# Token weights and residual moved into the expert tiles, and a rearranged final norm

### What is the reference?

```python
# x: [6250, 256] after the graph layer; y = layernorm(x)
topk_vals, topk_idx = top_k(y @ gate_w + gate_b, 2)        # 2 of 16 experts for each token
topk_w = softmax(topk_vals)
h = relu(einsum(y, w1) + b1)                               # 256 -> 512 for each expert
expert_out = einsum(h, w2) + b2                            # 512 -> 256
moe = sum(topk_w * expert_out[chosen])                     # two results for each token
z = y + moe
out = x + (z - mean(z)) / sqrt(var(z) + eps) * gamma + beta
```

### Which lines change?

The router's two weights of each token are stored as two more columns of `y_table`, so that a gathered row brings y and both weights. `side_of` tells whether a row is the first or the second result of its token; a second result drops its y. VectorE forms (result + b2) * weight + y in each expert tile, so that the two stored results of a token add up to y + moe. Behind the experts SP issues all loads of both halves at once, into room for all 53 tiles (five semaphores, one for two batches). VectorE adds the halves with one instruction for a batch and takes the statistics, ScalarE norms tile by tile, POOL multiplies by gamma with one instruction for a batch, and VectorE adds the residual with one. SP issues the stores behind the loads. The batch sizes change too. Apart from this, the load of `fdp` in the graph layer reports to the semaphore of the load ahead of it, and VectorE waits for both where TensorE waited for the one.

```diff
-        y_table = dram("y_table", [TT * TP, D])
+        y_table = dram("y_table", [TT * TP, D + 2])
...
+        tok = [routing(D + 2) for b in range(TKB)]
+        side_of = routing(2 * MT).rearrange("p (k i) -> p k i", k=2)
+        weight_rows = routing(2 * TT).rearrange("p (t k) -> p t k", k=2)
+        tok_weight = [routing(2) for b in range(2)]
...
-        got = [[part(3584 * b + 1792 * k, TB, D) for k in range(2)] for b in range(GR)]
-
-        sizes = (2, 5, 7, 7, 7, 7, 7, 7, 4)
-        assert sum(sizes) == TT and max(sizes) <= TB
+        got = [at_mem(k * TT * D, TT, D) for k in range(2)]
+
+        sizes = (2, 4, 6, 6, 7, 7, 7, 7, 7)
+        assert sum(sizes) == TT
...
-                    act.dma_start(fdp[q][0:TP, :], d16_table[bass.ds(i * TP, TP), :]).then_inc(fd_loaded[q], 16)
+                    act.dma_start(fdp[q][0:TP, :], d16_table[bass.ds(i * TP, TP), :]).then_inc(rel_loaded[q], 16)
...
-                        pe.wait_ge(fd_loaded[q], n(2) * 16 + 16)
...
-                    dve.wait_ge(rel_loaded[q], turns * 16 + 16)
+                    dve.wait_ge(rel_loaded[q], turns * 32 + 32)
...
+            sp.wait_ge(weights_known, 1)
+            sp.dma_start(y_table[:, D:D + 2].rearrange("(t p) d -> p t d", p=TP), weight_rows[0:TP, :, :]).then_inc(y_stored, 16)
...
+            for b in range(ER):
+                sp.wait_ge(eout_stored[b], 16 * (MT // ER))
+            for c, (a, z) in enumerate(last_batches):
+                full = min(z, TT - 1)
+                for h in range(2):
+                    at = RB + h * TT * TP
+                    sp.dma_start(got[h][0:TP, a:full, :],
+                                 results[at + a * TP:at + full * TP, :].rearrange("(t p) d -> p t d", p=TP)).then_inc(out_gathered[c // 2], 16)
+                    if z == TT:
+                        sp.dma_start(got[h][0:TLAST, full, :], results[at + full * TP:at + N, :]).then_inc(out_gathered[c // 2], 16)
             for c, (a, z) in enumerate(last_batches):
                 sp.wait_ge(out_ready, c + 1)
-                full = min(z, TT - 1) - a
-                sp.dma_start(out[a * TP:(a + full) * TP, :].rearrange("(t p) d -> p t d", p=TP),
-                             got[c % GR][0][0:TP, 0:full, :]).then_inc(out_stored[c % GR], 16)
+                full = min(z, TT - 1)
+                sp.dma_start(out[a * TP:full * TP, :].rearrange("(t p) d -> p t d", p=TP),
+                             got[0][0:TP, a:full, :]).then_inc(out_stored, 16)
                 if z == TT:
-                    sp.dma_start(out[(TT - 1) * TP:N, :], got[c % GR][0][0:TLAST, full, :]).then_inc(out_stored[c % GR], 16)
-            for b in range(GR):
-                stores = len(sizes[b::GR]) + ((len(sizes) - 1) % GR == b)
-                sp.wait_ge(out_stored[b], 16 * stores)
+                    sp.dma_start(out[full * TP:N, :], got[0][0:TLAST, full, :]).then_inc(out_stored, 16)
+            sp.wait_ge(out_stored, 16 * (len(sizes) + 1))
...
-            for b in range(ER):
-                pool.wait_ge(eout_stored[b], 16 * (MT // ER))
             for c, (a, z) in enumerate(last_batches):
-                b = c % GR
-                if c >= GR:
-                    pool.wait_ge(out_stored[b], 16 * (c // GR))
-                full = min(z, TT - 1) - a
-                for h in range(2):
-                    at = RB + (h * TT + a) * TP
-                    pool.dma_start(got[b][h][0:TP, 0:full, :],
-                                   results[at:at + full * TP, :].rearrange("(t p) d -> p t d", p=TP)).then_inc(out_gathered[b], 16)
-                    if z == TT:
-                        at += full * TP
-                        pool.dma_start(got[b][h][0:TLAST, full, :], results[at:at + TLAST, :]).then_inc(out_gathered[b], 16)
+                pool.wait_ge(out_normed, c + 1)
+                pool.tensor_tensor(got[1][0:TP, a:z, :], got[0][0:TP, a:z, :],
+                                   gamma_sb[0:TP, :].unsqueeze(1).to_broadcast([TP, z - a, D]), ALU.mult).then_inc(out_scaled, 1)
...
-            for c, (a, z) in enumerate(last_batches):
-                act.wait_ge(y_var, c + 1)
-                act.activation(sd[0:TP, a:z], mv[0:TP, a:z, 1], ACT.Sqrt,
-                               bias=epsc[0:TP, 0:1]).then_inc(y_sd_ready, 1)
+            for c in range(len(sizes) + 1):
+                if c < len(sizes):
+                    a, z = last_batches[c]
+                    act.wait_ge(y_var, c + 1)
+                    act.activation(sd[0:TP, a:z], mv[0:TP, a:z, 1], ACT.Sqrt,
+                                   bias=epsc[0:TP, 0:1]).then_inc(y_sd_ready, 1)
+                if c:
+                    act.wait_ge(y_moves_ready, c + 1)
+                    for t in range(*last_batches[c - 1]):
+                        ins = act.activation(got[0][0:TP, t, :], got[0][0:TP, t, :], ACT.Identity,
+                                             scale=rstd[0:TP, t:t + 1], bias=sd[0:TP, t:t + 1])
+                    ins.then_inc(out_normed, 1)
...
+            dve.tensor_copy(weight_rows, top_w[:, :, :].rearrange("p k t -> p t k")).then_inc(weights_known, 1)
...
+            link2(dve.tensor_scalar(side_of[:, 1, :], row, float(RB + TT * TP), None, ALU.is_ge))
+            dve.tensor_scalar(side_of[:, 0, :], side_of[:, 1, :], -1.0, 1.0, ALU.mult, ALU.add)
...
+                q, t = turns(2)[0], tok[turns(TKB)[0]]
+                dve.wait_ge(tok_turned, i + 1)
+                dve.tensor_scalar(tok_weight[q][:, 0:1], t[:, D:D + 1], side_of[:, 0, bass.ds(i, 1)], None, ALU.mult).then_inc(tok_weighted, 1)
+                dve.tensor_scalar(t[:, 0:D], t[:, 0:D], side_of[:, 0, bass.ds(i, 1)], None, ALU.mult).then_inc(tok_weighted, 1)
+                dve.wait_ge(tok_weighted, i * 4 + 2)
+                dve.scalar_tensor_tensor(out=tok_weight[q][:, 1:2], in0=t[:, D + 1:D + 2], scalar=side_of[:, 1, bass.ds(i, 1)],
+                                         in1=tok_weight[q][:, 0:1], op0=ALU.mult, op1=ALU.add).then_inc(tok_weighted, 1)
                 dve.wait_ge(expert_done, i + 1)
-                dve.tensor_tensor(eout[b], bank[4 + turns(2)[0]][:, 0:D], b2_row[turns(WR)[0]], ALU.add).then_inc(eout_ready, 1)
+                dve.tensor_tensor(eout[b], bank[4 + q][:, 0:D], b2_row[turns(WR)[0]], ALU.add).then_inc(tok_weighted, 1)
+                dve.wait_ge(tok_weighted, i * 4 + 4)
+                dve.scalar_tensor_tensor(out=eout[b], in0=eout[b], scalar=tok_weight[q][:, 1:2], in1=t[:, 0:D],
+                                         op0=ALU.mult, op1=ALU.add).then_inc(eout_ready, 1)
             expert_tiles(dve, keep_eout)
 
 
-            for c in range(len(sizes) + 1):
+            for c in range(len(sizes) + 2):
                 if c < len(sizes):
-                    g0, g1 = got[c % GR]
-                    tiles = range(*last_batches[c])
-                    dve.wait_ge(out_gathered[c % GR], 16 * 2 * (c // GR + 1 + (c == len(sizes) - 1)))
-                    for k, t in enumerate(tiles):
-                        ins = dve.scalar_tensor_tensor(out=g1[0:TP, k, :], in0=g1[0:TP, k, :], scalar=top_w[0:TP, 1, t:t + 1],
-                                                       in1=node_h[0:TP, t, :], op0=ALU.mult, op1=ALU.add)
+                    a, z = last_batches[c]
+                    dve.wait_ge(out_gathered[c // 2], 16 * 4)
+                    link2(dve.tensor_tensor(got[0][0:TP, a:z, :], got[0][0:TP, a:z, :], got[1][0:TP, a:z, :], ALU.add))
+                    for t in range(a, z):
+                        ins = dve.bn_stats(stats[0:TP, t, :], got[0][0:TP, t, :])
                     link2(ins)
-                    for k, t in enumerate(tiles):
-                        ins = dve.scalar_tensor_tensor(out=g0[0:TP, k, :], in0=g0[0:TP, k, :], scalar=top_w[0:TP, 0, t:t + 1],
-                                                       in1=g1[0:TP, k, :], op0=ALU.mult, op1=ALU.add)
-                    link2(ins)
-                    for k, t in enumerate(tiles):
-                        ins = dve.bn_stats(stats[0:TP, t, :], g0[0:TP, k, :])
-                    link2(ins)
-                    for t in tiles:
+                    for t in range(a, z):
                         ins = dve.bn_aggr(mv[0:TP, t, :], stats[0:TP, t, :])
                     ins.then_inc(y_var, 1)
-                if c:
-                    g0 = got[(c - 1) % GR][0]
-                    tiles = range(*last_batches[c - 1])
+                if 1 <= c <= len(sizes):
+                    a, z = last_batches[c - 1]
                     dve.wait_ge(y_sd_ready, c + 1)
-                    link2(dve.reciprocal(rstd[0:TP, tiles.start:tiles.stop], sd[0:TP, tiles.start:tiles.stop]))
-                    for k, t in enumerate(tiles):
-                        ins = dve.scalar_tensor_tensor(out=g0[0:TP, k, :], in0=g0[0:TP, k, :], scalar=mv[0:TP, t, 0:1],
-                                                       in1=gamma_sb[0:TP, :], op0=ALU.subtract, op1=ALU.mult)
-                    link2(ins)
```

(39 more changed lines are left out.)

### What does the profiler show before the change?

The page is one execution under the profiler, slowest core; times in us unless marked ns, Lnnn a source line. Parts: engine busy times, 40 slices in busy tenths (PEclk is TensorE's granted clock), DMA queues, the critical chain, the costliest instruction groups (busy, mean ns, idle before and its releaser), DMA issues.

```text
span 2199.6 us, 33945 instructions
## 1 busy us (share of the span) xinstructions
PE 1747.3 (79%) x10963; PEld 1274.4 (58%) x10963; DVE 1098.7 (50%) x2238; ACT 770.7 (35%) x1455; POOL 1316.0 (60%) x1345
## 2 busy tenths in 40 slices
PE   5996789898889988889898988682379999899500
PEld 3553456555556655556565655581179888788400
DVE  4462465666656665657565666418721111011298
ACT  2443343434334433334343443440033333333200
POOL 2645777777777777777777776003955544444310
PEclk9998999999999999999999999755589999999855
DMA  9546787877787777887877888221042344755565
GB/s 261 159 134 190 228 235 229 232 222 230 219 232 225 233 226 228 227 236 226 230 230 234 229 237 190 58 66 60 5 161 69 125 138 131 256 190 187 127 160 125
DMA packets 184262, 405.63 MB, mean 184 GB/s; under 512 B 31484, under 2 KB 96236, under 8 KB 184060
## 3 DMA queue, kind: packets, MB, share of 16 engines
q0 software_dynamic: 82992, 266.38, 42.2%
q1 hardware_dynamic: 76710, 93.80, 14.3%
q10 hardware_dynamic: 24486, 44.54, 7.5%
HBM read 353.42 MB, written 54.38 MB: 185 GB/s over the span
## 4 chain that ended last, share of the span: by engine, by line
PE 31%; POOL 29%; DMA 16%; issue 14%; DVE 8%; ACT 1%; SPq 1%; POOLq 0%; DVEq 0%; ACTq 0%
POOL mem L798 25%; DMA mem<-sv_table,idx 9%; PE psum L1147 8%; PE psum L1158 7%; PE psum L1001 5%; PE psum L923 3%; POOL mem L847 2%; PE psum L962 2%; PE psum L1101 2%; DMA mem<-results 2%; DMA mem<-in_w 2%; DMA mem<-y_table,token_rows 2%; PE psum L925 1%; PE psum L957 1%; PE psum L1136 1%
## 5 line engine op out<-in xcount | busy, mean ns | idle before, releaser
L798 POOL DMA_INDIRECT mem<-sv_table,idx x848 | 907.0, 1070 | 263.5 <-issue 252.3
L1001 PE MATMUL psum<-mem 128*120 128x264 f32 x1696 | 438.7, 405 | 1.4 <-DVE mem L1643 1.4
L1256 ACT ACTIVATE mem<-psum 128x1024 f32<-128x1024 f32 x212 | 216.9, 1023 | 547.0 <-PE psum L962 546.5
L1001 PEld LDWEIGHTS psum<-mem 128*120 128x120 f32 x1696 | 313.4, 194 | 61.0 <-issue 1.8
L962 PE MATMUL psum<-ident,mem 128*128 128x128 f32 x1696 | 236.8, 285 | 133.0 <-DMA mem<-sv_table,idx 132.8
L957 PE MATMUL psum<-mem 120*128 120x512 bf16 x1272 | 313.4, 382 | 14.2 <-DVE mem L1597 14.2
L962 PEld LDWEIGHTS psum<-ident,mem 128*128 128x128 f32 x1696 | 199.5, 145 | 203.7 <-DMA mem<-sv_table,idx 182.5
L2050 DVE TENSOR_TENSOR mem<-psum,mem 128x256 f32<-128x256 f32 x114 | 48.4, 425 | 413.9 <-PE psum L1158 413.9
L1633 DVE TENSOR_TENSOR mem<-mem,psum 128x1024 f32<-128x1024 f32 x212 | 244.5, 1215 | 1.8
L866 POOL DMA_INDIRECT results<-mem,result_rows x114 | 112.6, 987 | 204.9 <-DVE mem L2050 169.1
L1147 PE MATMUL psum<-mem 128*128 128x128 f32 x1824 | 227.7, 278 | 7.0 <-DMA mem<-in_w 4.0
(11 more groups left out here) (238 smaller groups left out, 1889.7 us busy)
## 6 DMA issues: line engine op xcount, KB each, us to landing
mem<-in_w SPq DMA_DIRECT2D x78, 512.0 KB, 5.4
mem<-rel_rows ACTq DMA_DIRECT2D x53, 480.0 KB
mem<-sv_table,idx POOLq DMA_INDIRECT x848, 4.2
sv_table<-mem SPq DMA_DIRECT2D x53, 240.0 KB, 2.5
mem<-results POOLq DMA_DIRECT2D x12, 840.0 KB, 10.2
d_table<-mem SPq DMA_DIRECT2D x53, 180.0 KB, 2.1
mem<-d_table ACTq DMA_DIRECT2D x53, 180.0 KB, 6.6
mem<-mask_rows ACTq DMA_DIRECT2D x212, 40.1 KB
```

What stands on the lines that cost most here:

```text
L798: pool.indirect_dma_start(ring[b][:, j, 0:2 * D], None, sv_table, bass.IndirectOffsetOnAxis(idx[b][:, j:j + 1], 0)).then_inc(gathered[b][c ...
L1001: ins = pe.matmul(acc_bank[0:TP, 0:ACC], onehot[:, j, :], ring[b][:, j, D:SLOT], start=(j == 0), stop=(j == TC - 1))
L1256: act.activation(ring[b][:, c * J:(c + 1) * J, 0:D].rearrange("p j (k e) -> p j k e", k=KB), zT[c % 2].rearrange("p k (j e) -> p j k e", j ...
```

### What were the times without the change?

| | |
|---|---|
| time, median of 3 runs (range) | 2199.65 us (2195.62 to 2200.05) |
| profiled execution: its own time | 2201.45 us |
| profiled execution: span | 2199.6 us |
| busy PE / DVE / ACT / POOL | 1747.3 / 1098.7 / 770.7 / 1316.0 us |
| DMA over the span | 405.63 MB, mean 184 GB/s |

### What happened to the run time?

Run time went down by 1.0%.

The changed kernel takes 2175.53 us (median of 4 runs, 2168.95 to 2188.13) against 2199.85 us before (2195.62 to 2203.14 in these runs). The ratio is 0.9899 with a 95% interval of 0.9862 to 0.9937: by it the kernel is about 22 us or 1.0% faster, less than half of the 50 us forecast.

The account below looks back on a forecast made before the run. The prediction took transfers to bound the last stage: 55 us of loads plus 28 us of stores, 83 us, about 84 us with start and end in place of 134, so 50 us less: 2150 us, 8 times in 10 between 2132 and 2172.

Parts of the forecast that it names:

- the 50 us forecast: Last stage, behind the last scatter: expected to take about 84 us in place of 134, so 50 us less.
- 84 us were forecast: Last stage: its expected length after the change, 83 us of transfers with start and end, in place of 134 us.
- 2 us were named beside it: Expert stage: later buffer releases and longer token rows may cost 2 us, while TensorE's pace should hold.
- turns to transfers: Last stage: 12.8 MB of loads, then 6.4 MB of stores, at an estimated 232 GB/s, 55 + 28 = 83 us.
- VectorE's 57 us: Last stage: VectorE keeps statistics, two batched additions and small work, 18 + 2 x 16 + 7 = 57 us.
- 1 us for start and end: Last stage: start and end bring the 83 us of transfers to about 84 us.
- 55 us were forecast: Last stage: 12.8 MB of loads, all queued at once, at an estimated 232 GB/s take 55 us.
- 28 us were forecast: Last stage: 6.4 MB of stores behind the loads, at an estimated 232 GB/s, take 28 us.
- norm and gamma run beside VectorE: Last stage: ScalarE needs at most 20 us and POOL 37 us, side by side with VectorE's 57 us.
- VectorE waits 3.5 us a tile for TensorE anyway: Expert stage: VectorE gets about 1.5 us more per tile but waits 3.5 us, so TensorE's pace should hold.
- the way in which the forecast had the time end slower: Expert stage: gathers of longer rows, or later results, stall TensorE 0.5 us in 114 tiles, 57 us: 2212 us; slower 0.06.
- The eight-byte weight rows and the merged semaphore: Ahead of the last stage: weight rows are stored while the routing still runs; the merged semaphore should change nothing.

### Why was the prediction wrong?

Direction and place were right, the size was off: 50 us were forecast and about 22 us measured, and the time of 2175.5 us lies outside the range by 3.5 us. In the profiled executions the gain fell 27 us short of the forecast: 21.5 us in the last stage (105.5 us where 84 us were forecast) and 8.7 us in the expert stage, for which the sum had no term (2 us were named beside it), less 2.9 us ahead of it.

**The main cause of the gain** is the last stage, which fell from 134.2 to 105.5 us because VectorE's work in it fell from 110.3 to 62.1 us and loads no longer wait for stores. With the expert half of the change alone (weights and y added in the expert tiles, the old order of loads) the stage was 119.1 us, with all loads issued at once as well 111.4 us, and with the norm on ScalarE and POOL, which is the whole change, 105.5 us.

**The step that failed** was that the last stage "turns to transfers" and takes their sum, 83 us, with VectorE's 57 us and all hand-overs hidden beside them and 1 us for start and end. The sizes were near: VectorE works 62.1 us, and loads run at 201 GB/s, so that 12.8 MB take about 64 us where 55 us were forecast; stores alone ran at 355 to 361 GB/s, by which 6.4 MB would take an estimated 18 us where 28 us were forecast. So the transfers by themselves come to about 82 us, near the forecast. But work and transfers don't overlap as assumed. VectorE can't begin before the first loads land, 11.4 us after the last scatter's issue, and then waits again for each pair of batches. While loads fill the DMA engines (58 us) it works only 29 us. When the pair of batches 6 and 7 has landed, 21 of 53 tiles are still before it, and the stage needs 45 us more: 25 us of VectorE's work without a pause, 13.5 us in which the last two batches pass through ScalarE, POOL and VectorE, and 6.2 us of the last store. The stores, which were to hide this work, wait for it: from 2147 us to the last store the DMA share is a third.

With nearly all loads left out the stage still took 80.2 us, so the engines' own chain is about as long as the transfers were forecast to be, and the loads cost 25 us on top of it. With a semaphore for each batch in place of one for two, the stage fell to 97.5 us in its trace: 8 of these 25 us came from VectorE waiting for a second batch when the first had landed. With the loads in two queues the rate hardly changed (214 against 201 GB/s), so the queue wasn't what held the loads back.

**That norm and gamma run beside VectorE**, on ScalarE and POOL, was right for most batches, but the forecast left out that a batch goes through three engines in a row, so that the last one has to pass through all of them. The timeline of the changed kernel's end, in order of time, shows it, and one stall in the middle:

```profile
2130.07 3.95 POOL L894 TENSOR_TENSOR mem<-mem,gamma_sb 120x1792 f32<-120x1792 f32 x1 [3.70 <-ACT mem L1421]
2131.73 4.18 DVE L2084 TENSOR_TENSOR mem<-mem 120x1792 f32<-120x1792 f32 x1 [3.57 <-DMA mem<-results]
...
2139.13 2.02 DVE L2100 TENSOR_TENSOR mem<-mem,node_x 120x1792 f32<-120x1792 f32 x1
...
2154.78 6.99 ACT L1421 ACTIVATE mem<-mem,sd,rstd 120x256 f32<-120x256 f32 x14 [0.52 <-DVE sd L2095]
...
2158.41 7.88 POOL L894 TENSOR_TENSOR mem<-mem,gamma_sb 120x1792 f32<-120x1792 f32 x2 [3.69 <-ACT mem L1421]
2162.41 7.70 DVE L2100 TENSOR_TENSOR mem<-mem,node_x 120x1792 f32<-120x1792 f32 x2 [5.32 <-POOL mem L894]
2170.51 1.82 SPq L728 DMA_DIRECT2D out<-mem  x1
```

ScalarE norms the last two batches, POOL multiplies both by gamma, VectorE adds both residuals, and only then the last store goes out. VectorE's residual for the first of the two begins when POOL begins the second (2162.41 us), and both additions together take 7.70 us where one takes 2.02 us with POOL idle (2139.13 us). In the same way a sum that starts at 2131.73 us, while POOL works from 2130.07 to 2134.02 us, ends at 2135.91 us, 1.9 us behind POOL's end, about what it takes alone: as if it had done nothing until POOL was done. The Trainium skill, SBUF — State Buffer, section "Who interferes with whom", says that the port pair that VectorE shares with POOL is an exclusive lock, and that a VectorE instruction with two SBUF inputs contends for it with a POOL instruction that reads SBUF. The trace agrees, with these 1.9 us behind POOL's end. At the end of the kernel this cost little, an estimated 1.8 us: the second addition had to wait for POOL's 2166.29 us anyway, and alone would have ended 2.02 us later, where it ended at 2170.11 us.

**The expert stage** was to grow by 2 us, as VectorE waits 3.5 us a tile for TensorE anyway; it grew by 8.7 us, and by 3.4 to 10.6 us in the six kernels with the changed experts, each against one trace of the kernel before. Slack on VectorE was the wrong thing to look at. Its second instruction makes each result 0.5 us later; POOL sends a result first and issues the next gather of token rows behind it, so gathers go out later. TensorE waited 19.0 us for them in place of 11.8 us. Between 1632 and 1744 us, where SP issues no loads of weights, there is no such wait in either trace. With gathers issued a tile earlier these waits vanished, and the stage took 463.0 us in place of 469.1 us. So the gathers went out too late; that the 0.5 us made them late fits, but no run takes that instruction out alone. With rows of 1024 bytes in place of 1032 the stage stayed long (473.6 us), so the wider rows, the way in which the forecast had the time end slower, aren't the cause.

The eight-byte weight rows and the merged semaphore cost nothing that the traces show, but a few us would be lost in their spread: the expert stage began at 1605.05 us before the change, at 1598.06 to 1609.24 us in the kernels that have both, and at 1601.45 us with rows of 1024 bytes, where no weight rows are stored. The semaphore was not tried alone.

### What carries over to other kernels?

When work is taken from a stage in which engine work and transfers take turns, the stage doesn't fall to the longer of the two: add what stands ahead of the first landing, the backlog when the last load lands, each hand-over of the last batch, and the last store. Let a consumer wait for the smallest piece that it can work on, and count the engines that the last piece has to pass through. Before adding latency to an engine that has slack, look at who issues transfers behind its results.

### What did the runs show of the hardware?

The rate of the DMA engines differed between the loads and the stores. In 40 equal slices from 2112 to 2177 us of the changed kernel:

```profile
GB/s 200 193 204 207 202 192 205 206 201 190 206 211 209 207 204 237 361 357 360 355 304 9 0 147 220 162 0 0 177 229 123 0 0 0 0 174 227 272 293 23
```

While loads of rows of 1024 bytes run, the slices show 190 to 211 GB/s with the engines full; at 201 GB/s the 12.8 MB of loads are through near 2137 us, and from there on only stores are left, with slices of 355 to 361 GB/s. Why these reads are slower was not tried; a second queue hardly helped (214 GB/s).

The loads were not all in the queue at once, as the forecast had it. SP was busy issuing the first 17 of them for 47.8 us, where the same 17 took 7.6 us with one tile of each batch loaded, and its first store went out at 2129.31 us, behind the last load, though the first batch had been ready since 2102.31 us. This didn't set the end: near 2146 us the stores that were ready were through (slices of 9 and 0 GB/s).

POOL's multiplication of 1792 columns took 4.0 us, 2.2 ns a column, less than the 2.7 ns of its operations on 256 columns before the change (0.70 us). ScalarE's norm of 256 columns, from and to SBUF, took 0.59 us, one every 0.51 us in a row, where 0.37 us had been assumed from a copy out of PSUM; it was off the path until the last batches.
